# The decay row products contract over 128 rows instead of 32

## The edit

`unit_sel` and `row_blocks` get 128 partitions instead of 32. GpSimd sets both to zero once at the beginning, between its first memsets and its masks, and counts `b_sub` for it, so that the later waits on `b_sub` go up by one. VectorE still writes only rows 0 to 31 of both. The G product reads all 128 rows of both.

```diff
--- before.py
+++ after.py
@@ -184,10 +184,10 @@
         z_exp = sb("z_exp", [128, NC, 2 * H])
         lgb, lga2 = sb("lgb", [128, U]), sb("lga2", [128, 2 * U])
         lnk, lgk, vs = sb("lnk", [128, U]), sb("lgk", [128, U]), sb("vs", [128, U])
-        unit_sel, unit_head = sb("unit_sel", [2 * UH, 4], f32r), sb("unit_head", [2 * UH, 4])
+        unit_sel, unit_head = sb("unit_sel", [128, 4], f32r), sb("unit_head", [2 * UH, 4])
         unit_four, is_low = sb("unit_four", [2 * UH, 8]), sb("is_low", [2 * UH, 1])
         row_high, row_part = sb("row_high", [2 * UH, C], f32r), maskf[0:2 * UH, :]
-        row_blocks = sb("row_blocks", [2 * UH, 4, C], f32r)
+        row_blocks = sb("row_blocks", [128, 4, C], f32r)
         gsum = sb("gsum", [128, HALVES, 2, UH])
         biasj, kdl, kds = sb("biasj", [128, U]), sb("kdl", [128, U]), sb("kds", [128, U])
         eg, egn, egC = sb("eg", [128, U]), sb("egn", [128, U]), sb("egC", [128, U])
@@ -333,6 +333,8 @@
             pool.memset(ident[:, :], 0.0)
             pool.memset(triu[:, :], 1.0)
             pool.memset(maskf[:, :], 0.0).then_inc(c_mem, 1)
+            pool.memset(unit_sel[:, :].bitcast(f32), 0.0)
+            pool.memset(row_blocks[:, :, :].bitcast(f32), 0.0).then_inc(b_sub, 1)
             pool.wait_ge(c_mem, 1)
             pool.affine_select(out=ident[:, :], in_=ident[:, :], compare_op=ALU.not_equal, fill=1.0,
                                base=0, pattern=[[-1, 128]], channel_multiplier=1)
@@ -342,10 +344,10 @@
                                base=0, pattern=[[1, 128]], channel_multiplier=-1).then_inc(c_pool, 1)
 
             pool.memset(sub_of[:, :], 1.0).then_inc(b_sub, 1)
-            pool.wait_ge(b_sub, 1)
+            pool.wait_ge(b_sub, 2)
             pool.affine_select(out=sub_of[:, :], in_=sub_of[:, :], compare_op=ALU.is_ge, fill=0.0,
                                base=0, pattern=[[-SB, 8]], channel_multiplier=1).then_inc(b_sub, 1)
-            pool.wait_ge(b_sub, 2)
+            pool.wait_ge(b_sub, 3)
             pool.affine_select(out=sub_of[:, :], in_=sub_of[:, :], compare_op=ALU.is_ge, fill=0.0,
                                base=SB - 1, pattern=[[SB, 8]], channel_multiplier=-1).then_inc(b_sub, 1)
             pool.wait_ge(c_pool, 1)
@@ -582,7 +584,7 @@
 
                     dve.wait_ge(FULL["G"], 2 * CH * a)
                 shape = [2 * UH, 4, C]
-                dve.tensor_tensor(row_blocks[:, :, :], row_part[:, :].unsqueeze(1).to_broadcast(shape),
+                dve.tensor_tensor(row_blocks[0:2 * UH, :, :], row_part[:, :].unsqueeze(1).to_broadcast(shape),
                                   unit_head[:, :].unsqueeze(2).to_broadcast(shape), ALU.mult).then_inc(r_blocks, 1)
 
             def carry(a):
@@ -642,9 +644,10 @@
                 dve.reduce_sum(unit_head[:, :], units.rearrange("k (q h) -> k h q", h=4), axis=mybir.AxisListType.X)
                 dve.reduce_sum(is_low[:, :], units[:, UH:2 * UH], axis=mybir.AxisListType.X)
                 dve.wait_ge(c_round, 2)
-                dve.scalar_tensor_tensor(out=unit_sel[:, :], in0=unit_four[:, 0:4], scalar=-1.0, in1=unit_four[:, 4:8],
+                dve.wait_ge(b_sub, 1)
+                dve.scalar_tensor_tensor(out=unit_sel[0:2 * UH, :], in0=unit_four[:, 0:4], scalar=-1.0, in1=unit_four[:, 4:8],
                                          op0=ALU.mult, op1=ALU.subtract).then_inc(c_round, 1)
-                dve.wait_ge(b_sub, 3)
+                dve.wait_ge(b_sub, 4)
                 for s in range(2):
                     last = dve.reduce_sum(in_sub[:, s:s + 1], sub_of[:, s::2], axis=mybir.AxisListType.X)
                 last.then_inc(c_round, 1)
@@ -1147,7 +1150,7 @@
 
                     pe.wait_ge(r_blocks, 3 * (c // CH) + 3)
                     k = 2 * (c % CH) + g
-                    last = pe.matmul(heads(out), unit_sel[:, k:k + 1].to_broadcast([2 * UH, 128]), row_blocks[:, :, :],
+                    last = pe.matmul(heads(out), unit_sel[:, k:k + 1].to_broadcast([128, 128]), row_blocks[:, :, :],
                                      start=True, stop=True, skip_group_check=True)
                     last.then_inc(FULL[kind], 1)
                     return
```

## The computation

```python
beta = jax.nn.sigmoid(n @ Wb)
alpha = jax.nn.sigmoid(n @ Wa)
...
def step(S, inp):
    q_t, k_t, v_t, a_t, b_t = inp
    kS = jnp.einsum('bhk,bhkv->bhv', k_t, S)
    bk = (b_t[..., None] * k_t)[..., :, None]
    S = a_t[..., None, None] * (S - bk * kS[..., None, :]) + bk * v_t[..., None, :]
    o = jnp.einsum('bhk,bhkv->bhv', q_t, S)
    return (S, o)
```

## Baseline

| | |
|---|---|
| time, median of 3 runs | 214.09 us (211.21 to 219.53) |
| time of the profiled execution | 211.06 us |
| its span, slowest core | 209.1 us (cores: 208.1 to 209.1) |
| TensorE busy | 201.4 us, 96% of the span |
| ScalarE busy | 128.1 us, 61% |
| VectorE busy | 104.8 us, 50% |
| GpSimd busy | 69.3 us, 33% |
| chain that ended last | PE 92%, ACT 4%, issue 1%, DVE 1% |
| granted TensorE clock | 0.999 to 1.0 on the 8 cores |
| the 8 G products (L1150) | 3.4 us busy, mean 466 ns, 32x512 moving |
| the 8 mask products (L1176) | 3.7 us busy, mean 482 ns, 128x512 moving |

### Profiler output for the unedited kernel

How to read it: one execution, slowest core, us unless ns; L and a number is a source line. 1 busy time by engine, 2 the same in 40 slices (tenths; PEclk the granted TensorE clock), 3 DMA queues, 4 the chain that set the end, 5 groups by cost and what they waited for, 6 DMA issues and landing times.

```text
span 209.1 us, 5339 instructions; the slowest of 8 cores (208.1 to 209.1 us)
## 1 busy us (share of the span) xinstructions
PE 201.4 (96%) x2148; PEld 175.4 (84%) x2148; DVE 104.8 (50%) x320; ACT 128.1 (61%) x256; POOL 69.3 (33%) x123
## 2 busy tenths in 40 slices
PE   7999999899999999999999999999999999997994
PEld 7988876677884576899889988698999999997994
DVE  1434048640559497259759683372446454134320
ACT  2165559999967978787566453584531664715641
POOL 4301844700038500029487200446930144012200
PEclk9999999999999999999999999999999999999999
DMA  4997600000000000000000000000000000000000
GB/s 88 303 298 245 202 0 2 0 5 0 0 3 2 0 3 5 3 3 0 3 2 0 3 0 3 6 3 0 3 0 2 3 0 3 0 0 0 3 25 25
DMA packets 3527, 6.51 MB, mean 31 GB/s; under 512 B 560, under 2 KB 2352, under 8 KB 3248
## 3 DMA queue, kind: packets, MB, share of 16 engines
q1 hardware_dynamic: 3088, 6.04, 9.7%
q10 hardware_dynamic: 416, 0.14, 0.4%
HBM read 5.92 MB, written 0.26 MB: 30 GB/s over the span
## 4 chain that ended last, share of the span: by engine, by line
PE 92%; ACT 4%; issue 1%; DVE 1%; POOL 0%; DVEq 0%; POOLq 0%
PE bank L1143 10%; PE bank L1168 7%; PE bank L1092 7%; PE bank L1018 6%; PE bank L1019 6%; PE bank L1090 5%; PE bank L1166 3%; PE bank L1041 3%; PE bank L1284 3%; PE bank L1293 3%; PE bank L1251 3%; PE bank L1327 3%; PE bank L1196 3%; PE bank L1332 3%; PE bank L1098 3%; PE bank L1274 3%
## 5 line engine op out<-in xcount | busy, mean ns | idle before, releaser
L792 ACT ACT_TABLE_LOAD x20 | 25.7, 1283 | 2.1 <-issue 1.8
L1143 PE MATMUL bank<-wqkv,nT 128*128 128x512 f32 x48 | 23.7, 608 | 0.8 <-ACT KT L921 0.7
L380 POOL TENSOR_TENSOR V<-V,vs 128x1024 f32<-128x1024 f32 x4 | 7.6, 1898 | 36.8 <-ACT vs L865 21.3
L1018 PE MATMUL bank<-l_hi,h_hi 128*128 128x256 f32 x64 | 16.7, 284 | 0.6 <-DVE l_hi L496 0.6
L1019 PE MATMUL bank<-l_hi,h_lo 128*128 128x256 f32 x64 | 16.4, 280 | 0.0
L403 POOL TENSOR_TENSOR P<-A,T 128x15 f32<-128x15 f32 (+7 forms) x30 | 8.1, 269 | 24.5 <-DVE A L664 22.1
L1143 PEld LDWEIGHTS bank<-wqkv,nT 128*128 128x128 f32 x48 | 8.0, 190 | 7.6 <-issue 3.6
L415 POOL TENSOR_TENSOR h_lo<-h,h_hi 128x512 fp32r<-128x512 f32 x8 | 10.0, 1273 | 12.5 <-ACT h_hi L962 11.6
L1092 PE MATMUL bank<-V,h 128*128 128x256 f32 x64 | 14.0, 379 | 0.0
L1092 PEld LDWEIGHTS bank<-V,h 128*128 128x128 f32 x64 | 12.2, 190 | 1.7
L1090 PE MATMUL bank<-l_lo,h_hi 128*128 128x256 f32 x64 | 12.9, 282 | 0.0
(11 more groups left out here) (218 smaller groups left out, 543.7 us busy)
## 6 DMA issues: line engine op xcount, KB each, us to landing
h<-in_h SPq DMA_DIRECT2D x2, 1024.0 KB, 9.9
wqkv<-in_wqkv SPq DMA_DIRECT2D x3, 512.0 KB, 12.7
w<-in_w SPq DMA_DIRECT2D x3, 256.0 KB, 5.9
wo<-in_wo SPq DMA_DIRECT2D x1, 512.0 KB, 16.5
wm<-in_wm SPq DMA_DIRECT2D x2, 256.0 KB, 15.6
out_x<-xin SPq DMA_DIRECT2D x2, 128.0 KB, 1.9
xin<-in_x SPq DMA_DIRECT2D x1, 128.0 KB, 3.2
xin<-in_x ACTq DMA_DIRECT2D x1, 128.0 KB, 3.5
```

What stands on the lines that cost most here:

```text
L380: pool.tensor_tensor(V[:, u, :], V[:, u, :], vs[:, u].unsqueeze(2).to_broadcast([128, H, 128]), ALU.mult).then_inc(v_scaled, 1)
L792: act.add_instruction(mybir.InstLoadActFuncSet(name=nc.get_next_instruction_name(), act_func_set_id=tables[f]))
L1018: pe.matmul(out, w_hi, x_hi, start=start, stop=False)
L1143: pe.matmul(out[:, :], nT[:, C * c:C * c + C], wqkv[:, x, 512 * g:512 * g + 512], start=True, stop=True).then_inc(FULL[kind], 1)
```

## Forecast, written ahead of the run

TensorE, busy 96% of the span, was taken as the bound. Ten shape changes at 0.09 us give 0.9 us at most, 0.7 us counted: 214.09 to 213.4 us; likeliest put at 212.3 us, range 209.8 to 214.9.

## On the chip

The kernel needs nearly the same time, 0.36% less.

| | before | after |
|---|---|---|
| median time, 23 runs each on the same chips | 211.52 us | 210.60 us |
| ratio of the times, 95% interval | | 0.9964 [0.9955, 0.9973] |
| span of the profiled execution, slowest core | 209.1 us | 208.6 us |
| spans of the 8 cores | 208.1 to 209.1 | 207.5 to 208.6 |
| TensorE busy | 201.4 us | 200.3 us |

The kernel became faster by 0.36%, which is 0.0036 x 211.52 = 0.76 us (0.57 to 0.95 by the interval). The first three runs of before had a median of 214.09 us; with 23 runs it is 211.52 us.

The account below looks back on a forecast made before the run.

Parts of the forecast that it names:

- ten changes of the weights' row shape: Around the 8 G products, in 6 places on TensorE, two beside a 32x32 block product: 10 x 0.09 = 0.9 us at most.
- the price of one change: Switching between 128-row and 32-row products on TensorE was put at 0.09 us in either direction.
- The way out: From a G product to the mask product behind it: 0.42 us against 0.33 us after a mask product, so 0.09 us.
- the way in: From the L1090 products into the G product: start at 46.83 instead of 46.74, so 0.09 us.
- The share that others hide: In the second half ScalarE's exponentials and the block chain hide part of the 0.9 us, leaving 0.7 us gained.
- The zero writes: Two added GpSimd memsets at the start, 0.5 us and 0.1 us, costing nothing because GpSimd then waits 2.16 us anyway.
- The way to a slower end: At the start, 0.6 us of memsets delays identity, masks and first transposes while the shape changes were hidden anyway: 214.7 us.
- The absolute time: Whole kernel: 213.4 us from the 214.09 us median, likeliest 212.3 us given lower single runs, range 209.8 to 214.9.

Follow-up runs that it names:

- first probe: Kernel after plus unread 512-column products behind its end, rows of 128, 32 and 64 and pairs; 0.230 to 0.232 us each in pure 128 and 32, 0.42 to 0.43 in pairs.
- second probe: Kernel after plus unread 512-column products, 64-row pairs first, full-row products in between; 0.42 to 0.43 us apart in pairs, 0.232 to 0.234 us a product.

## Review

### Why the prediction was right, and which step of it was not

**The direction, the mechanism and the total held.** The forecast was that the products themselves cost no more with 128 rows, that ten changes of the weights' row shape fall away on TensorE, and that about 0.7 us is gained. The median time fell from 211.52 to 210.60 us, ratio 0.9964 [0.9955, 0.9973], which is 0.76 us. The main cause of the outcome is the removed changes of shape: extra products behind the kernel's end stood 0.42 to 0.43 us apart where 32 or 64 rows and 128 rows took turns, and 0.23 us apart in pure rows of 32, of 64 and of 128. On the cores at the full granted clock the kernel before took 208.8 us, one with the zero writes and larger tensors but 32-row products 208.85 us, and one with the products of one half changed 208.4 us (first half) and 208.1 to 208.3 us (second half).

**The term that was mis-sized is the price of one change.** The prediction took 0.09 us for each way, so 0.9 us in all. It measured 0.19 us, so ten make 1.9 us on TensorE. The way out had been compared with a mask product whose successor came 0.33 us later. That mask product stood behind a wait, and its record begins with its own weight load; in an undisturbed row the next start comes after 0.23 us. And the way in showed only 0.09 us up to the start of the G product, because the G product's own exposed weight load, 0.10 us, lies behind that start. Seen over the whole stretch from the products of f1 ahead of the first three G products to those behind, the traces give 2.28 us before and 1.52 us after, for four changes.

**The share that others hide was mis-sized too, the other way.** The prediction let 0.2 of 0.9 us be hidden, and only in the second half. Of 1.9 us (10 x 0.19) on TensorE the way from 27 us to the end became shorter by 0.88 us. The first half lost most, though the prediction let it lose nothing: six of the ten changes lie there, 1.14 us, but the net is 0.30 us, because the last mask product waits for an exponential of ScalarE, 0.79 us instead of 0.26 us, and the G product ahead of it has its weight load held up for 0.27 us by ScalarE's reading of the bank it writes. The way of ScalarE to that exponential, part of it a wait for VectorE, became only 0.34 us shorter. The second half kept 0.51 of 0.76 us: its first mask product waits for ScalarE and comes 1.18 us behind the first G product, as before (1.19 us). The two wrong sizes, half the price and too small a hidden share, nearly cancel; the 0.7 us was right by that, not by its terms.

**The zero writes.** They were put at 0.5 and 0.1 us and measured 0.52 and 0.10 us. GpSimd waited 2.16 us at that place before and 1.88 us after, and the work behind it starts 0.02 us later. The way to a slower end, the first transposes held up, did not happen.

**The absolute time.** The likeliest time was put at 212.3 us, in a range of 209.8 to 214.9 us, and 210.6 us was measured. The base of three runs, 214.09 us, was 2.6 us above the median of 23, 211.52 us, and the prediction followed it half way. The range is several times wider than the effect, so that the time fell into it says little of the working.

### What to carry to other kernels

A small product that stands alone between full ones costs the row shape twice: here 0.19 us on entering and 0.19 us on leaving, while rows of zeros cost nothing. Give it all 128 rows where its unused rows can be zeroed once, or put products of the same few rows side by side (not tried in this kernel; in the extra products a row of sixteen with 32 rows paid for the change only at its two ends). Count the saving from the last product of the old shape ahead of it to the second one behind it, never from one product's record; then look which engine hands over next, for here about half of what TensorE gained was given back, nearly all of it in waits for ScalarE.

### What the runs showed that was not expected

**The clock fell during the extra products.** In the first probe TensorE never stood idle. Windows of core 0: time, busy times and counts of each engine, granted clock, DMA share, GB/s:

```profile
213.00:214.00 1.00, 1.00 (x4) 0.37 (x3) 0.00 (x0) 0.00 (x0) 0.00 (x0) 0.91 0.00 0
214.00:216.00 2.00, 2.00 (x4) 0.86 (x3) 0.00 (x0) 0.00 (x0) 0.00 (x0) 0.50 0.00 0
```

The granted clock of this core went from 1.0 (2.4 GHz) to 0.5 (1.2 GHz) after 16 products of 32 rows and three alternating ones, and stayed there. The other seven cores fell to 0.5 as well, in the row of 32-row products or in the pairs behind it. At that level sixteen products of 64 rows take 7.12 us up to the next shape; without the last step of 0.72 us that is 6.40 / 15 = 0.427 us a product. Pairs take 0.72 us a step, so a change costs about 0.30 us. In the second probe, with full-row products in between, cores 2 and 4 kept 1.0 to the end of their work, while cores 3, 5, 6 and 7 fell to 0.5 in the row of 64-row products or right behind it and were back at 1.0 while the last products still ran. That few rows are what lowered the clock was not tested alone. In the kernel before the clock never fell at the G products, so it has no part in the result.

**The first products run at half pace for a time of its own on each core.** The 28 filler products that begin at 1.41 us last from 4.75 to 6.13 us over the cores before, and from 4.94 to 6.28 us after. In the kernel before they start 0.21 us apart up to the 13th on core 2 and up to the 27th on core 1, and 0.11 us apart behind it, with no wait in between. Half the pace is what the lower of the two clock levels would give. The windows of the profile show a granted clock of 1.0 there, but its record begins only where the pace changes, at 4.3 us on core 2 and at 7.2 us on core 1; so the lower level is argued from the pace, and why it ends at another moment on each core stays open. The difference goes through to the end: in the kernel before the second input transposes of f1 start at 26.7 to 27.5 us, while the way from there to the end differs by only 0.4 us between the cores. So most of the 1 us by which the spans of one kernel's cores differ comes from it, more than this change is worth, and the distances in the table begin behind it.
